# A 16-group graph kernel: a new order of every engine's turn, of the first loads, and of the last checks

**Profiler page.** How to read it: one execution, slowest core, us unless ns; L and a number is a source line. 1 busy time by engine, 2 the same in 40 slices (tenths; PEclk the granted TensorE clock), 3 DMA queues, 4 the chain that set the end, 5 groups by cost and what they waited for, 6 DMA issues and landing times.

```text
span 599.1 us, 13375 instructions
## 1 busy us (share of the span) xinstructions
PE 502.5 (84%) x3543; PEld 357.7 (60%) x3604; DVE 458.3 (76%) x1563; ACT 443.4 (74%) x1525; POOL 320.6 (54%) x884
## 2 busy tenths in 40 slices
PE   0652899989999998989899989989898999989882
PEld 0542566666665666666666656666666666566552
DVE  2558457888979888888889798888889798866533
ACT  2335668787969788887879787888878797876660
POOL 0365535756575656747565756556475657552201
PEclk9999979999999999999999999999999999999995
DMA  5111011111101111111111011111111110000000
GB/s 146 35 36 66 5 42 50 36 54 55 54 21 54 52 55 54 53 51 41 54 54 55 19 54 54 55 54 48 46 52 53 55 54 20 19 19 18 19 21 34
DMA packets 15403, 27.17 MB, mean 45 GB/s; under 512 B 2096, under 2 KB 2864, under 8 KB 15328
## 3 DMA queue, kind: packets, MB, share of 16 engines
q1 hardware_dynamic: 10720, 17.91, 9.3%
q10 hardware_dynamic: 4608, 8.39, 3.7%
HBM read 17.91 MB, written 4.19 MB: 37 GB/s over the span
## 4 chain that ended last, share of the span: by engine, by line
PE 57%; DVE 27%; issue 7%; ACT 4%; POOL 2%; DMA 1%; SPq 1%; DVEq 0%; POOLq 0%; ACTq 0%
PE bank L1447 9%; PE bank L1435 8%; PE bank L1422 6%; PE bank L1421 5%; DVE x1s L1037 4%; DVE fo L1132 4%; PE bank L1445 4%; PE bank L1317 3%; DVE hh L1014 3%; PE bank L1408 3%; PE bank L1326 3%; PE bank L1433 2%; PE bank L1334 2%; DVE bns L1020 2%; DVE qe L958 2%
## 5 line engine op out<-in xcount | busy, mean ns | idle before, releaser
L1422 PE MATMUL bank<-sj,tb 128*128 128x64 bf16 (+1 forms) x383 | 86.9, 289 | 1.5
L1435 PE MATMUL bank<-w2c,ht 128*128 128x128 f32 x576 | 86.4, 291 | 0.0
L1435 PEld LDWEIGHTS bank<-w2c,ht 128*128 128x128 f32 x576 | 71.1, 193 | 16.6 <-issue 14.7
L707 ACT ACTIVATE sq<-bank 128x128 f32<-128x128 f32 x288 | 74.8, 275 | 8.3 <-PE bank L1435 8.0
L1421 PE MATMUL bank<-si,tb 128*128 128x64 bf16 (+1 forms) x356 | 76.8, 282 | 1.1 <-DVE sj L1094 0.6
L1447 PE MATMUL bank<-z,sit 128*128 128x128 f32 x512 | 75.0, 290 | 0.0
L1447 PEld LDWEIGHTS bank<-z,sit 128*128 128x128 f32 x512 | 62.8, 193 | 7.8 <-issue 0.2
L689 ACT ACTIVATE ht<-bank,b1c 128x512 f32<-128x512 f32 (+1 forms) x80 | 51.1, 639 | 14.4 <-PE bank L1422 14.2
L1103 DVE TENSOR_TENSOR sit<-bank,rstd 128x512 f32<-128x512 bf16 (+1 forms) x80 | 50.8, 634 | 14.3 <-PE bank L1408 10.1
L707 ACT ACTIVATION_READ_ACCUMULATOR sq<-bank 128x1 f32 x288 | 59.9, 208 | 0.0
L680 ACT ACTIVATE absd<-ch,mid_all 128x512 f16<-128x512 f16 x64 | 46.5, 727 | 11.5 <-DVE si L1085 11.3
(11 more groups left out here) (215 smaller groups left out, 1361.0 us busy)
## 6 DMA issues: line engine op xcount, KB each, us to landing
xts<-x_t SPq DMA_DIRECT2D x16, 256.0 KB, 2.8
x_all<-x_n SPq DMA_DIRECT2D x16, 256.0 KB, 3.1
adjt<-adj_t SPq DMA_DIRECT2D x16, 256.0 KB, 2.7
adjs<-adj_n SPq DMA_DIRECT2D x16, 256.0 KB, 3.0
x_all<-x1s ACTq DMA_DIRECT2D x16, 256.0 KB, 2.3
out<-fo ACTq DMA_DIRECT2D x16, 256.0 KB, 2.0
ch<-c_fp SPq DMA_DIRECT2D x1, 336.0 KB, 3.5
cf<-c_f SPq DMA_DIRECT2D x1, 192.0 KB, 2.3
```

Source lines behind the costliest of these rows:

```text
L707: last = fn(sq[:, cut(n)], y_ps[:, cut(n)], ACT.Square, accum_out=ss[:, s, n:n + 1])
L1422: last = mm(h_ps[:, cols_], tb[:, u, n, 128:256], sj[:, s, cols_], start=False, stop=(n == PARTS - 1))
L1435: last = mm(y_ps[:, cut(n)], ht[:, cut(n)], w2c[:, :], start=False, stop=(n == C - 1))
```

**Starting point.**

| what | value |
|---|---|
| median, lowest, highest | 595.9, 593.75, 596.3 us |
| the profiled execution: time, span | 600.93 us, 599.1 us |
| busy PE, PEld | 502.5 us (84%), 357.7 us (60%) |
| busy DVE, ACT, POOL | 458.3 us (76%), 443.4 us (74%), 320.6 us (54%) |
| chain that ended last | PE 57%, DVE 27%, issue 7%, ACT 4% |
| first matmul of the kernel | 14.94 us |
| one steady turn (the same chain at 253.00 us and at 286.01 us) | 33.0 us |

**Reference program.**

```python
def layer0(x, adj, att_w, att_b):      # hyperbolic, c = 1
    x_t = logmap0(x)
    att = sigmoid((x_t @ att_w[:D])[:, :, None] + (x_t @ att_w[D:])[:, None, :] + att_b) * adj
    x_local = logmap(x[:, :, None, :], x[:, None, :, :])
    return expmap(x, einsum('bij,bijd->bid', att, x_local))
def layer1(x, adj, W1, b1, W2, b2, gamma, beta):
    h = relu((x @ W1[:H])[:, :, None, :] + (x @ W1[H:])[:, None, :, :] + b1)
    y = layernorm(h @ W2 + b2) * gamma + beta          # one row for each pair of nodes
    return einsum('bij,bijh->bih', adj, y)
x = layernorm(x + layer0(x, adj, ...))
x = layernorm(x + layer1(x, adj, ...))
```

**Change tried.** Three things. Group 0's loads are issued among the constants, which now have three semaphores, and what a constant is needed for waits for its own part only. The output's sum takes x1 as its second term and `osb` as its last. The edge check moves from behind the last turn into it. And in every engine's list the steps stand in another order; DVE's list covers one group fewer at a time (`run_groups(dve, body, 4)` for 5). No step of the computation is dropped. The lists of ACT and POOL, and the middle of PE's, are left out here.

```diff
+            sp.dma_start(grp(x_all, 0), grp(x_n, 0)).then_inc(sem["loaded"], 16)
+            sp.dma_start(cf[:, :], c_f32).then_inc(sem["const_a"], 16)
+            sp.dma_start(wlr[:, :], att_w).then_inc(sem["const_a"], 16)
+            sp.dma_start(attb[:, :], att_b.partition_broadcast(128)).then_inc(sem["const_a"], 16)
+            sp.dma_start(xts[:, :], grp(x_t, 0)).then_inc(sem["xt_loaded"], 16)
+            sp.dma_start(adjt[:, :], grp(adj_t, 0)).then_inc(sem["adjt_loaded"], 16)
+            sp.dma_start(adjs[:, :], grp(adj_n, 0)).then_inc(sem["adj_loaded"], 16)
+            sp.dma_start(self_, c_sel).then_inc(sem["const_b"], 16)
+            sp.dma_start(ch[:, :], c_fp16).then_inc(sem["const_b"], 16)
+            sp.dma_start(w1c[:, :], W1).then_inc(sem["const"], 16)
+            sp.dma_start(b1c[:, :], b1).then_inc(sem["const"], 16)
+            sp.dma_start(w2[:, :], W2).then_inc(sem["const"], 16)
+            sp.dma_start(b2b[:, :], b2.partition_broadcast(128)).then_inc(sem["const"], 16)
+            sp.dma_start(gab[:, :], gamma.partition_broadcast(128)).then_inc(sem["const"], 16)
+            sp.dma_start(beb[:, :], beta.partition_broadcast(128)).then_inc(sem["const"], 16)
 
             def load_adj(g):
-                if not first(g):
+                if g > 0:
                     sp.wait_ge(sem["loaded"], 16 * g)
                     sp.wait_ge(sem["vt"], g)
                     sp.wait_ge(sem["bad"], g)
-                sp.dma_start(adjs[:, :], grp(adj_n, g)).then_inc(sem["adj_loaded"], 16)
+                    sp.dma_start(adjs[:, :], grp(adj_n, g)).then_inc(sem["adj_loaded"], 16)
 
             def load_x(g):
-                if not first(g):
+                if g > 0:
                     sp.wait_ge(sem["d2"], g)
                     sp.wait_ge(sem["lr"], g)
-                sp.dma_start(xts[:, :], grp(x_t, g)).then_inc(sem["xt_loaded"], 16)
-                sp.dma_start(grp(x_all, g), grp(x_n, g)).then_inc(sem["loaded"], 16)
+                    sp.dma_start(xts[:, :], grp(x_t, g)).then_inc(sem["xt_loaded"], 16)
+                    sp.dma_start(grp(x_all, g), grp(x_n, g)).then_inc(sem["loaded"], 16)
 
             def load_adjt(g):
-                if not first(g):
+                if g > 0:
                     sp.wait_ge(sem["w1"], g)
                     sp.wait_ge(sem["rk"], g)
-                sp.dma_start(adjt[:, :], grp(adj_t, g)).then_inc(sem["adjt_loaded"], 16)
+                    sp.dma_start(adjt[:, :], grp(adj_t, g)).then_inc(sem["adjt_loaded"], 16)
 
             def body(a):
                 if a is not None:
+                    load_adj(a)
...
             def finish_2(g):
                 pool.wait_ge(sem["fin1"], g + 1)
-                pool.wait_ge(sem["e_osb"], GB * g + GB)
-                tt(fin1[:, :], fin1[:, :], osb[:, :], ALU.add).then_inc(sem["fin2"], 1)
+                pool.wait_ge(sem["x1a"], 16 * g + 16)
+                tt(fin1[:, :], fin1[:, :], grp(x1_all, g), ALU.add).then_inc(sem["fin2"], 1)
 
             def finish_3(g):
                 pool.wait_ge(sem["fin2"], g + 1)
-                pool.wait_ge(sem["x1a"], 16 * g + 16)
-                tt(fin1[:, :], fin1[:, :], grp(x1_all, g), ALU.add).then_inc(sem["fin3"], 1)
...
-            act.wait_ge(sem["const"], 16 * 11)
-            act.wait_ge(sem["ones"], 1)
-            fn(selb[:, :], self_, ACT.Copy).then_inc(sem["selb"], 1)
-            fn(identb[:, :], ident, ACT.Copy).then_inc(sem["selb"], 1)
-            fn(trib[:, :], tri, ACT.Copy).then_inc(sem["selb"], 1)
-            fn(negb[:, :], ident, ACT.Copy, scale=-1.0).then_inc(sem["selb"], 1)
+            act.wait_ge(sem["ones"], 2)
+
+            def bf16_constants():
+                act.wait_ge(sem["const_a"], 16 * 3)
+                fn(identb[:, :], ident, ACT.Copy).then_inc(sem["selb"], 1)
+                fn(trib[:, :], tri, ACT.Copy).then_inc(sem["selb"], 1)
+                fn(negb[:, :], ident, ACT.Copy, scale=-1.0).then_inc(sem["selb"], 1)
+
+            def bf16_selectors():
+                act.wait_ge(sem["const_b"], 16 * 2)
+                act.wait_ge(sem["const"], 16 * 6)
+                fn(selb[:, :], self_, ACT.Copy).then_inc(sem["selb"], 1)
...
-            dve.wait_ge(sem["const"], 16 * 11)
+            def centred_weights():
+                dve.wait_ge(sem["const_b"], 16 * 2)
+                dve.wait_ge(sem["const"], 16 * 6)
...
+                    centred_weights()
+                if g == groups - 1:
+                    dve.wait_ge(sem["bad"], groups)
+                    v.tensor_reduce(fl[:, 0:1], bad_all[:, 0:groups], AX_X, ALU.add).then_inc(sem["badr"], 1)
...
+                    all_graphs_fit()
+
+            def all_graphs_fit():
+                dve.wait_ge(sem["nall"], 2)
+                ts(okn[:, 0:GB * groups], n_ps[:, 0:GB * groups], float(CAP), None, ALU.is_le).then_inc(sem["okn"], 1)
+                ts(fl[:, 1:2], n_ps[:, 128:129], 0.0, None, ALU.is_le).then_inc(sem["okn"], 1)
+                dve.wait_ge(sem["okn"], 2)
+                v.tensor_reduce(fl[:, 2:3], okn[:, 0:GB * groups], AX_X, ALU.min).then_inc(sem["okn"], 1)
+                dve.wait_ge(sem["okn"], 3)
+                tt(fl[:, 3:4], fl[:, 1:2], fl[:, 2:3], ALU.mult).then_inc(sem["okn"], 1)
+                dve.wait_ge(sem["okn"], 4)
+                ts(flagi[:, :], fl[:, 3:4], -1.0, 1.0, ALU.mult, ALU.add).then_inc(sem["flag"], 1)
...
-            def body(a, b, c, d, e, f):
-                if f is not None:
-                    finish_b(f)
+            def body(a, b, c, d, e):
+                if d is not None:
+                    col_hot(d, 0)
+                if b is not None:
+                    ranks_a(b)
+                    reciprocals(b)
                 if e is not None:
-                    row_hot_t(e, 3)
-                if d is not None:
-                    col_hot(d, 0)
-                if b is not None:
-                    reciprocals(b)
-                    keep_lr(b)
-                if e is not None:
-                    gamma_out(e, 2)
                     row_hot_t(e, 4)
                 if b is not None:
-                    ranks_a(b)
-                if d is not None:
-                    row_hot(d, 2)
-                if b is not None:
                     degrees(b)
+                    ranks_b(b)
                 if d is not None:
                     col_hot(d, 1)
                 if e is not None:
                     gamma_out(e, 3)
                 if d is not None:
                     row_hot(d, 3)
+                if c is not None:
+                    dot_x(c)
+                if d is not None:
+                    col_hot(d, 2)
+                if c is not None:
+                    sum_xm(c)
+                if d is not None:
                     row_hot(d, 4)
-                if b is not None:
-                    ranks_b(b)
-                if c is not None:
-                    dot_x(c)
-                    sum_xm(c)
-                if d is not None:
-                    col_hot(d, 2)
                 if c is not None:
                     dot_m(c)
                 if b is not None:
                     finish_a(e)
                 if c is not None:
                     clip_uq(c)
+                if b is not None:
+                    bad(b)
+                if d is not None:
+                    row_hot_t(d, 0)
+                if c is not None:
                     row_hot(c, 0)
                     recip_un(c)
-                if b is not None:
-                    bad(b)
-                if c is not None:
                     tanh(c)
-                if d is not None:
-                    row_hot_t(d, 0)
-                if b is not None:
+                if b is not None:
+                    denominator(b)
+                if d is not None:
+                    col_hot(d, 4)
+                if c is not None:
+                    recip_de(c)
+                if b is not None:
+                    clip_esig(b)
                     pairs_a(b)
-                    denominator(b)
-                if c is not None:
-                    recip_de(c)
-                if b is not None:
-                    clip_esig(b)
+                if d is not None:
+                    row_hot_t(d, 1)
+                if b is not None:
+                    pairs_b(b)
+                if c is not None:
+                    norm0_a(c)
+                if d is not None:
+                    gamma_out(d, 0)
+                if c is not None:
+                    stats0(c)
+                if d is not None:
+                    row_hot_t(d, 2)
+                if b is not None:
+                    exponent(b)
+                    clip_u(b)
                 if c is not None:
                     row_hot(c, 1)
-                if d is not None:
-                    row_hot_t(d, 1)
-                if b is not None:
-                    pairs_b(b)
-                if d is not None:
-                    gamma_out(d, 0)
```

(103 more changed lines are left out.)

155 lines of the change are left out of this document (61 added, 94 removed).

**Forecast.** TensorE was taken to bound the steady turn, its matmuls busy for 30.10 of 33.00 us. Gains of 12 + 6 + 3.4, some 21 us, gave 575 us, with 560 to 588 us as the range.

**Effect.** Run time went down by 3.5%.

The kernel takes 574.13 us (median of 4 runs, 572.57 to 577.86) against 594.99 us before: a ratio of 0.9654, with a 95% interval of 0.9624 to 0.9683, or 20.9 us less. Ratios and their intervals are worked out from the fast runs, so a ratio can differ a little from the quotient of the two medians beside it.

The account below looks back on a forecast made before the run.

Parts of the forecast that it names:

- the steady turns: Middle turns of 33.00 us: closing part of TensorE's gaps wins 0.8 us a turn, over some 15 turns 12 us.
- the start: Group 0's rows are prepared while constants still arrive; most of some 8 us behind the selector copy overlaps, 6 us won.
- the end: One GpSimd addition of 1.31 us leaves the last chain and the edge check of some 2.1 us moves earlier: 3.4 us.
- the output's normalization ahead of the one-hot: At 295 to 298 us VectorE normalizes before the one-hot TensorE awaits; putting it behind closes about 1 us of gap.
- The gap at the layernorm of x1: TensorE's gaps after the layernorm of x1: the chain of dependences stays, with more steps set between its parts; no size given.
- the forecast's strongest way to a slower kernel: Extra steps within x1's layernorm delay TensorE's transposes 2 us in each of 15 turns: 30 us, about 605 us; slower 0.05.
- The sum's order: At the kernel's end, one GpSimd addition of 1.31 us leaves the chain behind the last sum.
- the edge check: At the kernel's end, the check of some 2.1 us, up to 597.71 us, moves ahead of the end.

**Why the prediction was right, and where its steps were not.**

The forecast was 575 us, with 560 to 588 as the range; 574.13 us was measured. Its sum was 12 us from the steady turns, 6 from the start and 3.4 from the end. The total and the largest term are right in size; the mechanism given for the steady turns was wrong, the one for the end was half wrong, and two effects of some 15 us each were not seen. That the total came out within 1 us is in part luck, as the steps below show.

**The main cause.** The new lists of all engines, SyncE's order of loads among them, together with the new order of the output's sum give 15.6 us (579.69 against 595.29 us, with nothing else changed), and the first loads alone give 5.7 us (589.96 against 595.69 us). These two make up the whole gain of 20.9 us. Between 150 and 500 us TensorE had waited 11.9 us for VectorE's transposed one-hot `sit`, 7.8 us for the normalized `x1s` and 5.3 us for the gamma product `osb`; after, it waits 7.3 us for `sit`, the other two are no longer among its waits, and 4.4 us for a load and 3.5 us for the transposed x1 are new. Turns of 33.0 us became turns of about 31.3 us, where no half-rate stretch falls into them.

**Why x1s came in time.** Before, VectorE's four steps for x1s took 2.12 us, and a GpSimd product of 1.27 us started inside them; after, the same four took 1.12 us, and GpSimd's next product began as they ended. So it is in 15 of the 16 groups before, and in all 16 after. Before, TensorE's transposes began 0.06 us behind the steps; after, mostly 0.44 us behind them, a reserve that a stretch of 1 us would have used up. VectorE at its line for x1s, then GpSimd, in the kernel before:

```profile
290.88 2.12 DVE L1037 TENSOR_SCALAR x1s<-hh,mv,tiny 128x128 f32<-128x128 f32 x4
```

```profile
291.39 1.27 POOL L348 TENSOR_TENSOR w<-w,adjt 128x512 f32<-128x512 f32 x1 [3.11 <-ACT w L612]
```

The same two in the kernel after:

```profile
274.50 1.12 DVE L1052 TENSOR_SCALAR x1s<-hh,mv,tiny 128x128 f32<-128x128 f32 x4
...
276.98 1.18 DVE L919 TENSOR_SCALAR tiny<-tiny 128x4 f32<-128x4 f32 x1
```

```profile
275.57 1.28 POOL L350 TENSOR_TENSOR w<-w,adjt 128x512 f32<-128x512 f32 x1 [3.95 <-ACT w L624]
276.87 1.27 POOL L355 TENSOR_TENSOR dl<-l 128x512 f32<-128x512 f32 x1
```

The stretch did not vanish: it fell on L919, a step of four columns that takes 0.17 us when alone, and on one of the one-hots, and VectorE's busy time even rose by 9.9 us. It left the steps that TensorE waits for soonest. That was not run by itself; what stands for it is that two edits which put such a stretch ahead of a tile TensorE needs cost 14.3 and 15.0 us (below), and that the wait for x1s is gone in each kernel with the new lists. The Trainium skill states in "SBUF — State Buffer", section "SBUF: two separate sides", that GpSimd and VectorE, the latter in some of its modes or with two inputs in SBUF, take turns on a shared pair of ports, and that the one that comes second is blocked for the whole instruction. The traces agree: a step of 0.35 us that began 0.08 us behind a GpSimd addition of 1.27 us took 1.34 us and ended 0.15 us behind it.

**The step that failed: the output's normalization ahead of the one-hot.** The forecast said that the deepest gap, about 1 us before the one-hot of batch 3, closes once the normalization stands behind it, and took 0.8 us a turn. Moved alone in the kernel before, that step made it slower, 610.02 us against 595.69. The one-hot came earlier, but the normalization met the next GpSimd operation, took 2.07 us again, and held back the gamma product: TensorE's wait for that grew from 5.3 to 23.9 us between 150 and 500 us. In the real change the normalization takes 1.12 us, since GpSimd rests beside it: its new list puts the first part of the output's sum, which waits for this very tile, ahead of the product that stretched it in the other kernel. The kernel after:

```profile
279.25 1.12 DVE L1165 TENSOR_SCALAR fo<-fin,fmv,ftiny 128x128 f32<-128x128 f32 x4
...
280.51 1.04 POOL L484 TENSOR_TENSOR fin<-beb,deg_all 128x512 f32<-128x512 f32 x1 [1.62 <-DVE fo L1165]
```

The size was near by luck: the 13 middle turns fell from 428.2 to 419.0 us, 0.7 a turn, and the wait for the one-hot went only from 1.1 to 0.7 us a turn.

**The gap at the layernorm of x1 was said to stay.** The wait for `x1s` closed altogether, 7.8 us to none, of which the wait for the transposed x1, a later link of the same chain, took back 3.5 us; the forecast's strongest way to a slower kernel, more steps between the parts of that layernorm, did not come about.

**The sum's order is not an affair of the end.** The forecast booked it with 1.3 us there. With the old lists it costs 15 us (610.65 against 595.69 us, together with the edge check, which acts in the last turn alone, while the 13 middle turns grew by 14.9 us): the addition that no longer waits for the gamma product runs earlier and stretches a one-hot from 0.35 to 1.34 us, and the turn grows from 33.0 to 34.0 us. With the new lists and the old sum the gain is nothing (595.65 against 595.69 us), since the addition that waits stands ahead of the row split, for which TensorE then waits 5.2 us between 150 and 500 us. Together they win 15.6 us. Neither part has a price of its own that holds with the other list.

**The start was right.** The forecast took 6 us, and the first loads alone give 5.7.

**The end: the edge check hid behind the store.** The forecast took 2.1 us for it. From the end of the last `fo` to the end of the kernel it is 3.6 us before (595.54 to 599.1) and 3.3 us after (567.51 to 570.8), as the store of the output runs meanwhile, so about 0.3 us; it was not run by itself. The whole stretch from the last x1 transpose to the end still became 3.8 us shorter (45.4 to 41.6 us), and 3.4 us of that come without the check (42.0 us with new lists and new sum alone). A part is the clock, which was at half rate at the end of every kernel but from another moment on: the last eight matmuls by `sit` took 2.02 us before and 1.10 us after. So the 3.4 us forecast for the end came out near, though 2.1 of them had the wrong source. In the kernel before the store is issued while the check still has 2.1 us to go:

```profile
595.57 0.34 ACTq L727 DMA_DIRECT2D out<-fo  x1
```

**What was not seen: a new wait, and the clock.** SyncE now issues the adj load first, and that one waits for VectorE's last reading of adj (until 259.1 us in one turn); the load of `xts` behind it in the queue went out at 260.04 us, and TensorE waited up to 1.2 us for it ahead of its first multiplications by it, the logits. The new list of TensorE has a part in this: it reads the new `xts` 2.9 to 3.7 us behind the issue of the load, where the kernel before left 16.3 us. Behind that place the granted clock fell to its lower level, 1.2 GHz for 2.4, for 3.4 us in six of 13 turns, and those turns took some 2 us more. With the same change but the two x loads ahead of the adj loads the load goes out at 253.94 us, the wait and all six stretches are gone, and the kernel takes 558.68 us. So the change with this one order left as it was would have won some 36 us, and 15.4 of them were given back here. The forecast's 12 us for the steady turns came out near the measured ones partly because this loss stands against a larger gain. The Trainium skill says in "TensorE: Matmul & The Clock Gate", section "What's actually happening", that TensorE's clock follows how busy it has been. The traces agree as far as they go: TensorE stood idle for 1.16 us shortly ahead of the fall at about 264.8 us, and where that wait was taken away the clock did not fall.

Open stays which trait of that place lets the clock fall: waits of 0.3 to 0.4 us ahead of the logits were followed by a stretch in some turns and not in others, the kernel before waited up to 1.1 us for `sit` in every steady turn and kept its clock, and the edit also moved the adj loads.

**What to carry to other kernels.**

Read a step's duration beside what GpSimd does in the same microseconds: where the same VectorE instruction has two lengths, a reordering moves the long one about, and what counts is whether it falls on a step that TensorE waits for next. Lists of several engines and the waits inside their steps are one schedule: here one part alone gave nothing and the other, with the edge check, cost 15 us, so such parts are tried together as well as singly. Of loads on one queue, put one that waits late behind those that are wanted soon, and look at the granted clock behind every new wait of TensorE, since a wait of a microsecond or less came with another two here.

**What the runs showed of the hardware that had not been expected.**

A GpSimd operation of 1.27 us stretches even very small steps of VectorE over SBUF: a step on 128x4 values took 1.18 us for 0.17, and one of the same size 1.21 for 0.16, while `sit` and `sj`, which read PSUM, kept their 0.7 us beside it. Not every step over SBUF is stretched. In the kernel before, a reciprocal and a TENSOR_SCALAR on the same 128x4 tile begin beside one GpSimd product; the first keeps its 0.16 us, and the second takes 0.65 us for 0.17 and ends with the product:

```profile
298.02 0.16 DVE L911 RECIPROCAL tiny<-tiny 128x4 f32<-128x4 f32 x1
298.10 0.65 DVE L913 TENSOR_SCALAR tiny<-tiny 128x4 f32<-128x4 f32 x1
```

```profile
297.46 1.26 POOL L361 TENSOR_TENSOR wt<-w,dl 128x512 f32<-128x512 f32 x1
```

Reductions of 128x512 values in SBUF kept their 0.68 us beside such operations too.

TensorE's clock fell to half rate while it was nearly fully busy. In the 10 us ahead of the fall at about 264.8 us it was busy for 9.29:

```profile
253.00:263.00 10.00, 9.29 (x65) 5.84 (x64) 9.73 (x36) 8.66 (x35) 6.38 (x28) 1.00 0.32 104
```

In the last of these 10 us began the wait of 1.16 us, and eight matmuls with two columns each followed; in the kernel with the x loads first the same eight, without the wait, brought no fall in any turn.
